# Seven landing slots instead of four for the first five groups of an adjacency matrix

### Which function is being tuned?

```python
def _L0_gnn_ref(node_feats, adj_matrix, w_self, w_neigh):
    adj_f = adj_matrix.astype(node_feats.dtype)
    s = adj_f @ node_feats[:, 0]
    has_neigh = jnp.sum(adj_matrix, axis=1) > 0
    s = jnp.where(has_neigh, s, jnp.zeros_like(s))
    neigh_term = s[:, None] * jnp.sum(w_neigh, axis=1)[None, :]
    return jax.nn.relu(node_feats @ w_self.T + neigh_term)

def _L1_gnn_ref(x, adj, W_self, b_self, W_nb, b_nb, W_comb, b_comb):
    mask = (adj > 0).astype(x.dtype)
    deg = jnp.sum(mask, axis=1, keepdims=True)
    agg = mask @ x / jnp.maximum(deg, 1.0)
    self_f = x @ W_self + b_self
    nb_f = agg @ W_nb + b_nb
    out = jnp.concatenate([self_f, nb_f], axis=-1) @ W_comb + b_comb
    return jax.nn.relu(out)

x = _layernorm(x + _L0_gnn_ref(x, adj, ...), axis=-1)
x = _layernorm(x + _L1_gnn_ref(x, adj, ...), axis=-1)
```

### What was edited?

For the first five groups (chunks 0 to 79) the loads go round seven landing slots instead of four. The three further slots are 3072 words per partition at the start of the mask's row of groups 5, which is written only from chunk 80 on; from there the loads go round the four slots of `arena` again. `slot_of` gives the slot of a chunk and `uses` the chunks that have had it, from which the waits of both sides are counted. SyncE's loop over registers becomes 127 written-out loads with constant addresses. Chunks 4, 5 and 6 have no wait any more; chunk n waits for chunk n-7 to be turned (instead of n-4) up to chunk 79, chunk 80 for chunk 77, chunk 81 for 78, chunk 82 for 79, chunk 83 for 73, and chunk n from 84 on for n-4.

```diff
--- before.py
+++ after.py
@@ -51,6 +51,7 @@
 CT = 2
 CHUNKS = JT // CT
 SLOTS = 4
+MORE = 3
 EARLY = 5
 LEAD = EARLY - 1
 
@@ -108,6 +109,9 @@
         SLOTW = CT * IW
         stage = [arena[:, k * SLOTW:(k + 1) * SLOTW].bitcast(I32) for k in range(SLOTS)]
         GD = TPG * D
+        for k in range(MORE):
+            o = (GROUPS - 3) * ROW32 + k * SLOTW
+            stage.append(part32[:, o:o + SLOTW].bitcast(I32))
         x0 = arena[:, SLOTS * SLOTW:SLOTS * SLOTW + GD]
         x0T = arena[:, SLOTS * SLOTW + GD:SLOTS * SLOTW + 2 * GD]
         x1s = arena[:, SLOTS * SLOTW + 2 * GD:SLOTS * SLOTW + 3 * GD]
@@ -188,7 +192,7 @@
         fin = acc1
 
 
-        names = """w0_in comb_in bias_steps bsum_ready xc_in wn_in ident_in b_in raw_in adj0 adj1 adj2 adj3 x0_in
+        names = """w0_in comb_in bias_steps bsum_ready xc_in wn_in ident_in b_in raw_in x0_in
             x0T_in ones_set xs_ready wprod_ready wprod_taken bias_ready mask_ready l0_ready
             s_ready srow_ready comb_ready comb_taken scol_ready rdeg_ready pre_ready u_ready
             st_ready mv_ready r_steps rstd_ready x1s_ready hi_ready lo_ready sum_ready
@@ -198,9 +202,18 @@
             wscale_steps wscale_ready wparts_ready ident16_ready agg_hi agg_lo nb_scale_ready
             turned xT_taken l0_taken shift_ready pool_steps last_shift act_out""".split()
         S = {n: sem(n) for n in names}
-        adj_in = [S["adj%d" % k] for k in range(SLOTS)]
+        adj_in = [sem("adj%d" % k) for k in range(SLOTS + MORE)]
         x_early_in = [sem("x_early_in%d" % e) for e in range(EARLY)]
         out_done = [S["out_done%d" % k] for k in range(2)]
+
+        def slot_of(n):
+
+            wide = (GROUPS - 3) * CHUNKS
+            return n % (SLOTS + MORE) if n < wide else n % SLOTS
+
+        def uses(n):
+
+            return [m for m in range(n + 1) if slot_of(m) == slot_of(n)]
 
         block = ctx.enter_context(nc.Block())
 
@@ -208,21 +221,18 @@
         @block.sync
         def _(sp):
             def load(chunk, slot):
-                sp.dma_start(stage[slot], adjT[bass.ds(chunk, 1), :, :].rearrange("c p n -> p (c n)")
-                             ).then_inc(adj_in[slot], 16)
+                sp.dma_start(stage[slot], adjT[chunk]).then_inc(adj_in[slot], 16)
 
             load(0, 0)
 
             sp.dma_start(x_early[0], xtile[0]).then_inc(x_early_in[0], 16)
             sp.dma_start(ident[:, :], ident_d).then_inc(S["ident_in"], 16)
             sp.dma_start(w0[:, :], w0T).then_inc(S["w0_in"], 16)
-            for s in range(1, SLOTS):
-                load(s, s)
-            with sp.Fori(1, GROUPS * CHUNKS // SLOTS) as m:
-                for s in range(SLOTS):
-
-                    sp.wait_ge(S["mask_ready"], m * SLOTS + (s + 1 - SLOTS))
-                    load(m * SLOTS + s, s)
+            for n in range(1, GROUPS * CHUNKS):
+                if len(uses(n)) > 1:
+
+                    sp.wait_ge(S["mask_ready"], uses(n)[-2] + 1)
+                load(n, slot_of(n))
             for n, g in enumerate(FINAL_ORDER):
                 for h in range(2):
 
@@ -365,9 +375,10 @@
                     act.wait_ge(S["bias_ready"], 1)
                 for c in range(CHUNKS):
 
-                    act.wait_ge(adj_in[c % SLOTS], 16 * (g * CHUNKS // SLOTS + c // SLOTS + 1))
+                    n = g * CHUNKS + c
+                    act.wait_ge(adj_in[slot_of(n)], 16 * len(uses(n)))
                     o = (g * JT + c * CT) * IW
-                    nc.scalar.activation(mask8[:, o:o + CT * IW], stage[c % SLOTS], ACT.Sign, saturate=False
+                    nc.scalar.activation(mask8[:, o:o + CT * IW], stage[slot_of(n)], ACT.Sign, saturate=False
                                          ).then_inc(S["mask_ready"], 1)
             def transposed(n):
                 for h in range(2):
```

### Where does the old version spend its time?

How to read it: one execution, slowest core, us unless ns; L and a number is a source line. 1 busy time by engine, 2 the same in 40 slices (tenths; PEclk the granted TensorE clock), 3 DMA queues, 4 the chain that set the end, 5 groups by cost and what they waited for, 6 DMA issues and landing times.

```text
span 391.5 us, 6018 instructions
## 1 busy us (share of the span) xinstructions
PE 358.6 (92%) x2086; PEld 193.7 (49%) x2086; DVE 188.6 (48%) x577; ACT 190.0 (49%) x217; POOL 65.7 (17%) x166
## 2 busy tenths in 40 slices
PE   2998684998799989999999999999999999999991
PEld 1765342544354444444444445445665565655570
DVE  3344931965627428146038017203675465364285
ACT  2466664676666666566666400003543425515254
POOL 4000021037000000000000000500062433542521
PEclk9999986899999999999999999999999999999996
DMA  8998999999999999889998500000000101101102
GB/s 276 411 372 283 346 328 396 363 352 339 357 330 342 334 322 330 319 314 318 340 331 325 205 2 0 3 0 0 2 19 37 55 0 56 54 2 54 55 1 107
DMA packets 23176, 79.07 MB, mean 202 GB/s; under 512 B 2717, under 2 KB 2864, under 8 KB 23152
## 3 DMA queue, kind: packets, MB, share of 16 engines
q1 hardware_dynamic: 21168, 72.16, 51.0%
q0 software_dynamic: 1984, 6.58, 4.5%
HBM read 74.54 MB, written 4.19 MB: 201 GB/s over the span
## 4 chain that ended last, share of the span: by engine, by line
PE 61%; DMA 29%; ACT 6%; DVE 1%; SPq 1%; issue 1%; ACTq 0%; DVEq 0%
PE work L895 31%; DMA arena<-adjT_dram 29%; PE acc L895 13%; PE acc L1026 6%; ACT mask L370 5%; PE acc L1018 5%; PE acc L1020 2%; PE psS L868 2%; PE psS L989 1%; PE psX L989 1%; PE work L886 1%; SPq L211 1%; DVE stats L536 0%; DVE arena L728 0%; DVE arena L734 0%
## 5 line engine op out<-in xcount | busy, mean ns | idle before, releaser
L370 ACT ACTIVATE mask<-arena 128x1024 fp8e4<-128x1024 int32 x128 | 135.3, 1057 | 85.6 <-DMA arena<-adjT_dram 85.4
L895 PE MATMUL work<-mask,x1hl 128*128 128x512 fp8e4 x672 | 149.2, 380 | 2.5 <-DVE x1hl L581 2.0
L895 PEld LDWEIGHTS work<-mask,x1hl 128*128 128x128 f16 x672 | 64.9, 98 | 79.5 <-DVE x1hl L581 3.2
L895 PE MATMUL acc<-mask,x1hl 128*128 128x512 fp8e4 x352 | 85.1, 392 | 1.8 <-DVE x1hl L581 1.8
L895 PEld LDWEIGHTS acc<-mask,x1hl 128*128 128x128 f16 x352 | 34.7, 102 | 42.4 <-issue 6.6
L392 ACT ACTIVATE mask<-mask 128x1024 f16<-128x1024 f32 (+1 forms) x9 | 8.5, 963 | 57.3 <-DVE mask L685 43.7
L413 ACT ACTIVATE arena<-acc,wunscale 128x256 f32<-128x256 f32 x32 | 15.0, 470 | 43.4 <-PE acc L1026 43.2
L728 DVE SCALAR_TENSOR_TENSOR arena<-acc,nb_scale,arena 128x256 f32<-128x256 f32 x32 | 15.4, 481 | 39.9 <-ACT arena L413 39.7
L868 PE MATMUL psS<-mask,xs 128*32 128x512 fp8e4 x256 | 22.5, 387 | 9.1 <-ACT mask L370 8.9
L308 POOL TENSOR_TENSOR arena<-x1hl 128x256 f32<-128x256 f16 x32 | 21.0, 688 | 34.3 <-DVE x1hl L581 34.3
L1026 PE MATMUL acc<-wself_hi,arena 128*128 128x256 f16 x128 | 26.5, 275 | 0.0
(11 more groups left out here) (125 smaller groups left out, 349.1 us busy)
## 6 DMA issues: line engine op xcount, KB each, us to landing
arena<-adjT_dram SPq DMA_DIRECT2D x128, 512.0 KB, 5.3
out_dram<-arena SPq DMA_DIRECT2D x16, 256.0 KB, 2.0
mask<-xtile_dram POOLq DMA_DIRECT2D x4, 512.0 KB, 10.2
arena<-xT_dram POOLq DMA_DIRECT2D x3, 512.0 KB, 7.4
arena<-xtile_dram POOLq DMA_DIRECT2D x3, 512.0 KB, 7.0
mask<-xtile_dram SPq DMA_DIRECT2D x1, 512.0 KB, 4.3
mask<-wc_dram POOLq DMA_DIRECT2D x1, 512.0 KB, 8.0
w<-w0T_dram SPq DMA_DIRECT2D x1, 256.0 KB, 7.1
```

Source lines behind the costliest of these rows:

```text
L370: nc.scalar.activation(mask8[:, o:o + CT * IW], stage[c % SLOTS], ACT.Sign, saturate=False).then_inc(S["mask_ready"], 1)
L895: last = mm(dst[:, h * IW:(h + 1) * IW], x1hl[:, o:o + P], mask8[:, (g * JT + j) * IW:(g * JT + j + 1) * IW], start=(start and part == 0), ...
```

### How fast was the old version?

| | |
|---|---|
| median of 3 runs | 395.3 us (395.18 to 395.88) |
| span of the profiled execution | 391.5 us |
| busy: PE, PEld, DVE, ACT, POOL | 358.6, 193.7, 188.6, 190.0, 65.7 us |
| adjacency loads (L211) | 128 of 512 KB, median 5.3 us from issue to landing |
| mask activations (L370) | 128, mean 1057 ns, 135.3 us in all |
| ScalarE idle before them, for the landing | 85.4 us |
| HBM read | 74.54 MB |

### Faster or slower?

Faster: a run takes 3.3% less time than it did.

With the change the kernel takes 383.49 us (median; 382.59 to 384.24) against 395.59 us (395.18 to 399.29) of the kernel before in the same comparison: a ratio of 0.9669, 95% interval 0.9624 to 0.9715. That is 12.1 us less. The spans of the two profiled executions, 391.5 and 382.4 us, differ by 9.1 us. The two traces can place 9.1 us. Of the other 3, 2.3 are the distance of the trace of before from its median, and 0.7 that of the trace of after from its own.

A forecast was written before the change was run, and what follows sets the result against it. Taken as bound by the adjacency stream up to 142 us, then by TensorE's own work: 6.8 us from the faster stream less 1.6 us at chunk 80 leaves 5.2; 0.8 of that, about 4.2 us, gives 391.1 us, range 386.5 to 396.0.

The forecast's parts named there:

- The lead of the stream: Adjacency stream over chunks 0 to 79: the deeper ring brings it 6.8 us forward, 5.2 us after the charge at chunk 80.
- the share of it that TensorE uses: TensorE behind the adjacency stream: 0.8 of the 5.2 us lead becomes gain, about 4.2 us.
- The rate, the step that failed: Adjacency loads of chunks 0 to 79: three more slots raise the average from 347 to 365 GB/s, giving 6.8 us.
- The ring's shrinking at chunk 80: Return to four slots at chunk 80: costs one chunk of about 1.6 us, leaving 5.2 us.
- The small margin that the prediction saw at group 5: Group 5's last pair of sums: waits 0.29 us for a mask, so its masks must come forward too.
- How much TensorE follows: TensorE, never idle from 120 to 140 us: group 3's work must begin earlier; 0.8 of 5.2 us is gained.
- The way to a slower kernel: First loads crowded by six unguarded chunks, group 5 stalling: 3 us lost against 1 us gained, 397.3 us; slower 0.17.
- The clock: TensorE's window at a clock of 0.74: part may come back as it idles less; no size given.

### Why was the prediction wrong?

The forecast was 391.1 us, 386.5 to 396.0, with faster the likeliest. The direction and the mechanism were right (more loads outstanding, masks sooner, TensorE idle for less time); the sizes were not, and the time of 383.49 us lies below the range. The lead of the stream was put far too low, which is the step that failed, and the share of it that TensorE uses too high.

**The main cause.** With four landing slots the stream of 512 KB loads left the DMA engines partly idle (share 0.93 to 0.96, 327 to 343 GB/s away from other loads). A slot was taken for 5.2 us until its chunk landed and for 1.06 us of ScalarE's activation. With more slots the engines are full (share 1.02 to 1.03, 405 to 408 GB/s from 40 to 120 us), masks come sooner, and TensorE's matmuls no longer stand idle for them: 7.4 us of such waits in group 1 and 1.5 us in group 4 are gone. That it is the depth and not the change of the loop was shown: the written-out loads with four slots take 394.58 us, five slots 383.96 us.

**The rate, the step that failed.** The prediction put the deeper ring at 365 GB/s, midway between the steady level of before (343) and the best window (387), and got a lead of 6.8 us at chunk 80. It was 408 GB/s, and the last mask of group 4 came 18.5 us earlier (122.25 for 140.73 us). The page before held better evidence: the slice from 10 to 20 us, in which several loads ran side by side, moved 411 GB/s. Here the rate with more depth is what the engines did with a full queue, and not a mean of that and the starved rate. The Trainium skill ("DMA: Bandwidth & Descriptors", Bandwidth) measured 425 GB/s for a 16 MB load on one core with the other idle, and names about 358 as the share of each core when both stream. The traces here come within 5% of the first: this core alone held 405 to 408 GB/s for 80 us. The second is for two streaming cores, which no run here has.

**The ring's shrinking at chunk 80.** 1.6 us were charged. There is a dent: ScalarE waits 1.01 and 1.75 us there, as the timeline of after shows, and the rate falls to 297 GB/s from 120 to 140 us.

```profile
122.25 1.06 ACT L381 ACTIVATE mask<-arena 128x1024 fp8e4<-128x1024 int32 x1 [0.19 <-DMA arena<-adjT_dram]
124.31 1.06 ACT L381 ACTIVATE mask<-arena 128x1024 fp8e4<-128x1024 int32 x1 [1.01 <-DMA arena<-adjT_dram]
127.12 1.06 ACT L381 ACTIVATE mask<-arena 128x1024 fp8e4<-128x1024 int32 x1 [1.75 <-DMA arena<-adjT_dram]
```

It costs nothing: the last mask of group 5 starts at 148.60 us, and TensorE takes it in the sums that start at 159.20 us. The small margin that the prediction saw at group 5 was real before (a wait of 0.29 us) and went away with the stream's lead.

**How much TensorE follows.** 0.8 of the lead was assumed; in the two traces it was 9.1 of 18.5 us, a half. The reasoning held (TensorE had no idle time from 120 to 140 us, so the gain had to be made earlier), but not its number. The prediction went by the 14.1 us that the weight loads waited for masks; part of that passes under running matmuls, and the matmuls themselves waited 8.9 us in all, which the profile before also shows. The largest part was made in group 1, where TensorE has few products to fill in with: 7.4 us of waits for masks went, 3.0 us came back as a wait for VectorE. With seven slots for the first two groups alone the kernel took 386.82 us (9.4 us gained); with seven slots for groups 2 to 4 alone 391.02 us (5.2 us), though the stream was then as fast from 60 to 120 us. In the kernel before, between 66 and 140 us, TensorE's matmuls never waited for a mask, and the lead of 7.2 us that the stream had at group 1 grew to 19.5 us largely without use. With the measured lead of 18.5 us, the share of 0.8 would have given 14.8 us and 380.8 us, 2.7 us below what was measured, so the two errors worked against each other: with a share of a half and the lead as forecast it would have said 393.0 us. That it missed by 7.6 us and not by 9.5 is luck.

**The way to a slower kernel.** The prediction priced a crowding of the first loads at 3 us. In the trace of after the identity landed so that TensorE began at 9.19 us for 7.44, but this isn't tied to the slots: with seven slots for the first two groups alone, and so the same first loads, it began at 7.55 us, and with five slots at 7.50. By the end of group 0's sums the late start was made up (37.74 and 37.59 us).

**The clock.** The stretches at the lower of the clock's two levels (1.2 GHz, a granted clock of 0.50) moved and became shorter. The longest of each kernel followed a stretch in which TensorE was mostly idle: 2.58 of 8 us busy before (first two lines), 0.05 of 4 us after (last two).

```profile
56.00:64.00 8.00, 2.58 (x20) 0.55 (x19) 0.69 (x1) 4.41 (x5) 3.69 (x7) 0.83 0.96 360
64.00:68.00 4.00, 3.17 (x13) 2.11 (x14) 1.31 (x5) 1.10 (x2) 0.00 (x0) 0.50 1.03 400
44.00:48.00 4.00, 0.05 (x1) 0.06 (x2) 3.62 (x21) 3.17 (x3) 0.00 (x0) 0.87 1.03 410
48.00:52.00 4.00, 4.00 (x10) 1.86 (x11) 2.82 (x8) 2.23 (x3) 0.05 (x1) 0.50 1.03 407
```

The window from 60 to 80 us was granted 0.74 before and 1.00 after; 40 to 60 us 0.91 and then 0.83, 80 to 100 us 1.00 and then 0.91. As lost full-speed time that is an estimate of (0.26 + 0.09) x 20 = 7.0 us before and (0.17 + 0.09) x 20 = 5.2 us after. The clearest place is the stretch between the `columns` of groups 1 and 2, where the matmuls wait for no mask in either kernel (before, then after):

```profile
65.40:92.50 27.10, 25.77 (x130) 14.12 (x130) 18.25 (x61) 18.09 (x18) 7.24 (x10) 0.89 0.97 354
59.90:85.50 25.60, 23.19 (x131) 12.79 (x131) 18.23 (x61) 19.23 (x19) 7.27 (x10) 1.00 1.03 409
```

At the full clock the same matmuls take 2.6 us less, and 1.1 us of it is lost to a new wait for x1. Over groups 1 to 4 TensorE's busy time is 2.4 of the 9.1 us. No run changed the clock alone, so that this part is the clock's is likely and not shown.

### What carries over to other kernels?

If a load's issue waits for its slot, the DMA share is a little under 1 and other windows of the same trace reach a higher rate, the stream is short of depth: cost the deeper ring at the full-queue rate, and try one more slot first, since here five slots gave 383.96 us and seven 383.49. An estimate from the profile before would have said so: a slot was taken for 5.3 us of landing and 1.06 us of activation, so four slots of 512 KB carry 330 GB/s (measured 327 to 343) and five would carry 412, as much as the best slice of that profile (411). Then ask where the consumer idles for the stream and how long the next wait behind it is; the lead gained elsewhere is worth little (12 us of the stream's lead were won in groups 2 to 5, and 3.5 us of TensorE's). Space that a later stage will fill can lend the slots meanwhile, and here falling back to the small ring cost TensorE nothing, since the stream was 18.5 us ahead.

### What did the runs show of the hardware?

The step from four to five slots of 512 KB is sharp: between 80 and 120 us the rate goes from 325 to 345 GB/s up to 400 to 406, with no more than 0.4 us added to a load's landing (5.2 to 5.6 us). Going on to seven adds 2.2 us of landing time (7.8 us) and next to no rate (405 to 408). A mean share of 0.93 to 0.96 looks full and hid a fifth more throughput: the share counts time in which packets are under way, and the bytes moved in it rose more (343 to 408 GB/s) than the share did (0.96 to 1.03). So with four slots the engines were idle for part of the time, and they also moved fewer bytes in the time counted as busy; the cause of the second, no run shows.
